# A message pass that applies its first weight after the aggregation

### What does this kernel compute?

```
h = relu(layernorm(x)); x = x + (adj.T @ h) / adj.sum(axis=0)          # pass 0
h = relu(layernorm(x)); x = x + relu((d1 (adj+I) d1) @ h @ W_l1)       # pass 1, "conv1"
h = relu(layernorm(x)); x = x + relu((d2 (adj+I) d2) @ (h @ W_l2 + b)) # pass 2, "conv2"
u = relu(layernorm(x))
for _ in range(3):
    v = mlp(adj @ u, uv_W1..3, uv_b1..3)                               # passes 3, 5, 7
    u = mlp(adj @ v, vu_W1..3, vu_b1..3)                               # passes 4, 6 (the last u is not needed)
return x + v                # mlp: three linear layers, each with a leaky relu
```

### Which lines change?

The rows that the first message pass (now `uv_first`) aggregates are the relu of the normalised rows, without a weight. VectorE writes them straight into `h_next` in the second convolution's tail; the transposes (`turn_norm`), the copy to `cols` (`copy_norm`), the multiplication by the weight and the store from `ps` are gone from that tail, and the relu is part of the split. In the tail of the first message pass ScalarE copies the accumulator to `cols`, TensorE applies the weight in one multiplication of 512 columns for each half, and the bias step reads its result; the steps behind it stand one slot later.

```diff
@@ ScalarE
-                        elif kind == "conv":
+                        elif kind == "conv1":
                             eng.wait_ge(conv_next_ready[h], G - SC + 1)
+                        elif kind == "conv2":
+                            eng.wait_ge(normed[h], norm_turn(G) + 1)
...
-                        split_hi(j, h_next[:, j * TH:(j + 1) * TH, :], ACT.Copy)
+                        split_hi(j, h_next[:, j * TH:(j + 1) * TH, :], ACT.Relu if kind == "conv2" else ACT.Copy)
...
+            def relu_hi(h, G, s):
+
+                eng.wait_ge(normed[h], norm_turn(G) + 1)
+                split_hi(HALVES - 2 + h, rows[:, h, :, :], ACT.Relu)
...
-                    if i == 0:
+                    if not weighed:
+                        eng.wait_ge(first_done[h], mlp_turn(G) + 1)
+                    elif i == 0:
...
+            def mlp_first(*more):
+                return lambda G, s: slots([(3, 3, copy_acc), (6, 7, biased(0, 0, weighed=False)), (10, 13, biased(1, 0)),
+                                           (16, 19, biased(2, 0)), *more], G, s)
...
-                "conv2": conv(d_inv2, (19, 28, store_next(hw_done, conv_turn, conv_next_ready, 1))),
-                "conv2_end": conv_end(d_inv2, (19, 25, tail_hi(hw_done, conv_turn))),
+                "conv2": conv(d_inv2),
+                "conv2_end": conv_end(d_inv2, (15, 21, relu_hi)),
+                "uv_first": mlp_first((22, 25, mlp_store)), "uv_first_end": mlp_first((22, 25, mlp_hi)),
...
@@ VectorE
+            def mlp_first(*more):
+                return lambda G, s: slots([(7, 10, split_rows(0, weighed=False)), (13, 16, split_rows(1)), *more], G, s)
...
-                "conv2": conv(), "conv2_end": conv_end((20, 26, tail_lo)),
+                "conv2": conv(False), "conv2_end": conv_end((18, 24, relu_lo)),
+                "uv_first": mlp_first(), "uv_first_end": mlp_first((22, 25, tail_lo)),
...
@@ TensorE
             def first_uv_weight(h, G, s):
 
-                eng.wait_ge(norm_t_copied[h], G - SC + 1)
-                for q in range(TH):
-                    op = eng.matmul(tail(h, q), cols[:, h, q, :], mw[:, 0, :], start=True, stop=True)
-                op.then_inc(hw_done[h], 1)
+                eng.wait_ge(acc_copied, copies(G, h))
+                eng.matmul(tail(h), mw[:, 0, :], cols[:, h, :, :].rearrange("p q f -> p (q f)"),
+                           start=True, stop=True).then_inc(first_done[h], 1)
...
+            def mlp_first():
+                return lambda G, s: slots([(2, 3, first_uv_weight), (6, 9, layer(1, 0)), (12, 15, layer(2, 0)),
+                                           (18, 21, weigh_v(1))], G, s)
...
-                "conv2": conv(turn, first_uv_weight), "conv2_end": conv_end(turn, first_uv_weight),
+                "conv2": conv(turn), "conv2_end": conv_end(turn),
+                "uv_first": mlp_first(), "uv_first_end": mlp_first(),
```

More of the change, by code:

```diff
@@ L125, in build @@
         mw_split = sem("mw_split")
+        first_done = sems("first_done", 2)
+        first_ready = sems("first_ready", 2)
         rows_split = [sems(f"rows{i}_split", 2) for i in (1, 2)]
@@ L206, in whole_program @@
             between()
-            for p, kind, end in ((1, "conv1", "message_end"), (2, "conv2", "conv1_end"), (3, "uv", "conv2_end"),
-                                 (4, "vu", "uv_end"), (5, "uv", "vu_end"), (6, "vu", "uv_end"), (7, "last", "vu_end")):
+            for p, kind, end in ((1, "conv1", "message_end"), (2, "conv2", "conv1_end"), (3, "uv_first", "conv2_end"),
+                                 (4, "vu", "uv_first_end"), (5, "uv", "vu_end"), (6, "vu", "uv_end"), (7, "last", "vu_end")):
                 base = p * SC
@@ L305, in superchunk @@
                        .then_inc(ring_landed[ring_slot(k)], 16)
-            no_tails = dict.fromkeys(("message", "message_end", "conv1", "conv1_end", "conv2", "conv2_end", "uv", "uv_end",
+            no_tails = dict.fromkeys(("message", "message_end", "conv1", "conv1_end", "conv2", "conv2_end", "uv_first", "uv_first_end",
+                                      "uv", "uv_end",
                                       "vu", "vu_end", "last"), lambda G, s: {}) | {"start0": {}}
@@ L442, in relu_scaled, with biased @@
                 return step
-            def biased(i, kind):
+            def biased(i, kind, weighed=True):
                 def step(h, G, s):
-                    if i == 0:
+                    if not weighed:
+                        eng.wait_ge(first_done[h], mlp_turn(G) + 1)
+                    elif i == 0:
                         eng.wait_ge(pieces_used, (G + 1) * PER)
@@ L454, in step @@
                         op = eng.activation(to[:, h, :, :].rearrange("p q f -> p (q f)"),
-                                            acc(s % 2, h) if i == 0 else tail(h), ACT.Prelu, bias=mb[:, b:b + 1],
+                                            acc(s % 2, h) if i == 0 and weighed else tail(h), ACT.Prelu, bias=mb[:, b:b + 1],
                                             alpha=SLOPE)
-                    op.then_inc(acc_copied if i == 0 else act_ready[i - 1][h], 1)
+                    op.then_inc(first_ready[h] if not weighed else acc_copied if i == 0 else act_ready[i - 1][h], 1)
                 return step
@@ L469, in mlp @@
                                            (15, 18, biased(2, kind)), *more], G, s)
+            def mlp_first(*more):
+                return lambda G, s: slots([(3, 3, copy_acc), (6, 7, biased(0, 0, weighed=False)), (10, 13, biased(1, 0)),
+                                           (16, 19, biased(2, 0)), *more], G, s)
             def conv(d_inv, *more):
-                return lambda G, s: slots([(3, 4, copy_acc), (6, 14, relu_scaled(d_inv)), (15, 24, copy_norm), *more],
-                                          G, s)
+                return lambda G, s: slots([(3, 4, copy_acc), (6, 14, relu_scaled(d_inv)), *more], G, s)
             def conv_end(d_inv, *more):
-                return lambda G, s: slots([(3, 4, copy_acc), (6, 12, relu_scaled(d_inv)), (15, 21, copy_norm), *more],
-                                          G, s)
+                return lambda G, s: slots([(3, 4, copy_acc), (6, 12, relu_scaled(d_inv)), *more], G, s)
             def split_weights_hi():
@@ L483, in split_weights_hi @@
                     eng.activation(mw_hi[:, 2 * kind:2 * kind + 2, :], matrices, ACT.Copy).then_inc(mw_split, 1)
-            conv_turn = lambda G: G - SC
             mlp_store = store_next(v_turned, mlp_turn, next_ready, SC)
@@ L492, in _ @@
                 "message_end": lambda G, s: slots([(16, 23, weighted_hi)], G, s),
-                "conv1": conv(d_inv1, (19, 28, scale_hw(False))),
-                "conv1_end": conv_end(d_inv1, (19, 25, scale_hw(True)), (20, 26, scaled_hi)),
-                "conv2": conv(d_inv2, (19, 28, store_next(hw_done, conv_turn, conv_next_ready, 1))),
-                "conv2_end": conv_end(d_inv2, (19, 25, tail_hi(hw_done, conv_turn))),
+                "conv1": conv(d_inv1, (15, 24, copy_norm), (19, 28, scale_hw(False))),
+                "conv1_end": conv_end(d_inv1, (15, 21, copy_norm), (19, 25, scale_hw(True)), (20, 26, scaled_hi)),
+                "conv2": conv(d_inv2),
+                "conv2_end": conv_end(d_inv2, (15, 21, relu_hi)),
+                "uv_first": mlp_first((22, 25, mlp_store)), "uv_first_end": mlp_first((22, 25, mlp_hi)),
                 "uv": mlp(0, (21, 24, mlp_store)), "uv_end": mlp(0, (21, 24, mlp_hi)),
@@ L500, in _ @@
             }
-            refill = {kind: refilled_hi(of) for kind, of in (("message", "message"), ("conv1", "conv"),
-                                                             ("conv2", "conv"), ("uv", "mlp"), ("vu", "mlp"))}
+            refill = {kind: refilled_hi(of) for kind, of in (("message", "message"), ("conv1", "conv1"),
+                                                             ("conv2", "conv2"), ("uv_first", "mlp"), ("uv", "mlp"),
+                                                             ("vu", "mlp"))}
             def weights_here():
@@ L570, in _, with refilled_lo @@
             start0_norm(0)
-            def refilled_lo(base):
+            def refilled_lo(base, relu=False):
                 return {REFILL[j]: [lambda j=j: split_lo(j, operand_count(base + SC),
-                                                          h_next[:, j * TH:(j + 1) * TH, :])]
+                                                          h_next[:, j * TH:(j + 1) * TH, :], relu)]
                         for j in range(HALVES - 2)}
@@ L580, in end_lo, with relu_lo @@
                 split_lo(HALVES - 2 + h, operand_count(G + 1), rows[:, h, :, :])
+            def relu_lo(h, G, s):
+                split_lo(HALVES - 2 + h, operand_count(G + 1), rows[:, h, :, :], True)
             def tail_lo(h, G, s):
@@ L684, in split_weights_lo, with split_rows @@
                        .then_inc(mw_split, 1)
-            def split_rows(i):
+            def split_rows(i, weighed=True):
```

(31 more changed lines are left out.)

### What did one profiled run look like?

One profiled execution on the slowest core, in us unless ns is written; L12 is line 12 of the kernel. 1 busy time (PEld: TensorE's weight loads), 2 busy tenths in 40 slices (PEclk: granted clock), 3 DMA queues, 4 the chain that ended last, 5 costly groups with the idle time before them and its releaser, 6 DMA issues.

```text
span 1597.2 us, 23042 instructions
## 1 busy us (share of the span) xinstructions
PE 1580.4 (99%) x8268; PEld 1347.5 (84%) x8268; DVE 1267.0 (79%) x1584; ACT 1282.3 (80%) x1605; POOL 130.8 (8%) x117
## 2 busy tenths in 40 slices
PE   7999999999999999999999999999999999999998
PEld 7999996888788887888888888888888888888886
DVE  4202139999999999988988889988898888988986
ACT  6666687788887787788888788888788888888885
POOL 2200121211412203000000000000000000000000
PEclk9999999999999999999999999999999999999999
DMA  9999999998888998989999889898989998989995
GB/s 333 346 326 323 321 319 353 321 321 306 269 308 303 319 307 300 315 304 315 303 310 306 301 301 317 309 305 302 303 303 316 307 308 303 304 302 314 327 325 169
DMA packets 142675, 492.85 MB, mean 309 GB/s; under 512 B 15441, under 2 KB 23633, under 8 KB 142561
## 3 DMA queue, kind: packets, MB, share of 16 engines
q1 hardware_dynamic: 134160, 486.86, 88.7%
q10 hardware_dynamic: 7920, 3.93, 0.8%
q0 software_dynamic: 480, 0.59, 0.1%
HBM read 489.23 MB, written 2.10 MB: 308 GB/s over the span
## 4 chain that ended last, share of the span: by engine, by line
PE 80%; DVE 3%; issue 1%; DMA 1%; POOL 0%; ACT 0%; DVEq 0%
PE ps L869 24%; PE ps L856 24%; PE ps L859 24%; PE ps L941 2%; DVE lo L593 2%; PE ps L924 1%; PE ps L923 1%; PE ps L922 1%; DMA ring<-in_adj_t 1%; POOL ring L799 0%; PE ps L906 0%; PE ps L885 0%; PE ps L899 0%; PE ps L892 0%; DVE rows L536 0%
## 5 line engine op out<-in xcount | busy, mean ns | idle before, releaser
L593 DVE TENSOR_TENSOR lo<-ring,hi 128x1024 fp32r<-128x1024 f32 x784 | 950.2, 1227 | 124.2 <-ACT hi L383 88.2
L383 ACT ACTIVATE hi<-ring 128x1024 fp32r<-128x1024 f32 x784 | 824.3, 1060 | 207.2 <-PE ps L869 176.5
L856 PE MATMUL ps<-hi,h_lo 128*128 128x512 f32 x1792 | 560.3, 394 | 0.3 <-ACT hi L383 0.3
L869 PE MATMUL ps<-lo,h_hi 128*128 128x512 f32 x1792 | 554.9, 391 | 2.5 <-DVE lo L593 1.8
L859 PE MATMUL ps<-hi,h_hi 128*128 128x512 f32 x1792 | 552.6, 390 | 0.0
L869 PEld LDWEIGHTS ps<-lo,h_hi 128*128 128x128 f32 x1792 | 334.0, 188 | 78.8 <-DVE lo L593 10.5
L859 PEld LDWEIGHTS ps<-hi,h_hi 128*128 128x128 f32 x1792 | 336.4, 188 | 70.9
L856 PEld LDWEIGHTS ps<-hi,h_lo 128*128 128x128 f32 x1792 | 330.1, 188 | 64.2 <-ACT hi L383 0.7
L837 PE MATMUL ps<-kept,ring 128*128 128x129 f32 x2048 | 230.3, 276 | 9.0 <-ACT kept L331 9.0
L837 PEld LDWEIGHTS ps<-kept,ring 128*128 128x128 f32 x2048 | 230.2, 193 | 9.0 <-issue 9.0
L366 ACT ACTIVATE hi<-ring 128x1024 fp32r<-128x1024 f32 x128 | 134.9, 1054 | 67.8 <-DMA ring<-in_adj 63.9
(11 more groups left out here) (78 smaller groups left out, 566.2 us busy)
## 6 DMA issues: line engine op xcount, KB each, us to landing
ring<-in_adj_t SPq DMA_DIRECT2D x784, 512.0 KB, 4.9
ring<-in_adj SPq DMA_DIRECT2D x128, 512.0 KB, 5.2
kept<-in_adj_t SPq DMA_DIRECT2D x16, 512.0 KB, 6.8
out<-xs ACTq DMA_DIRECT2D x8, 256.0 KB, 5.0
xs<-in_x ACTq DMA_DIRECT2D x7, 256.0 KB, 6.9
xs<-in_x SPq DMA_DIRECT2D x1, 256.0 KB, 3.7
mw<-in_L_gnn_uv_W POOLq DMA_DIRECT2D x3, 64.0 KB, 5.1
h_next<-in_L_gnn_vu_W POOLq DMA_DIRECT2D x2, 64.0 KB, 5.3
```

The costliest lines, as they stand in the source:

```text
L383: eng.activation(hi[:, k % HI, :], piece_source(k, s, G), ACT.Copy).then_inc(hi_ready, 1)
L593: eng.tensor_tensor(lo[:, k % LO, :], piece_source(k, s, G), hi[:, k % HI, :].bitcast(F32), ALU.subtract).then_inc(lo_ready, 1)
L856: eng.matmul(acc(s % 2, h), b[:, k, :], hi[:, k % HI, h * BANK:(h + 1) * BANK], start=first, stop=False)
L869: op = eng.matmul(acc(s % 2, h), a[:, k, :], lo[:, k % LO, h * BANK:(h + 1) * BANK], start=False, stop=last)
```

### How long did it take before?

| what | value |
|---|---|
| time, median of three runs | 1599.11 us (1598.6 to 1599.48) |
| the profiled execution's own time | 1599.15 us |
| its span in the trace | 1597.2 us |
| TensorE matmuls busy | 1580.4 us (99%) |
| TensorE weight loads busy | 1347.5 us (84%) |
| ScalarE busy | 1282.3 us (80%) |
| VectorE busy | 1267.0 us (79%) |
| granted TensorE clock | 1.00 |
| DMA | 492.85 MB, mean 309 GB/s |

### What was expected?

The prediction took TensorE to bound the kernel where the change acts: 9.7 us removed less 7.0 us added gave 2.7 us gained. It expected 1596.3 us, between 1593.6 and 1598.7 us 8 times in 10.

### Faster or slower?

The edit hardly moved the run time (+0.16%).

| what | before | after |
|---|---|---|
| time, median of 18 runs | 1599.51 us (1597.75 to 1600.08) | 1601.74 us (1600.66 to 1602.88) |
| the profiled execution's own time | 1599.15 us | 1601.37 us |
| span in the trace | 1597.2 us | 1599.5 us |
| matmuls busy | 1580.4 us | 1580.3 us |

The ratio is 1.0016 (95% interval 1.0009 to 1.0023): the change costs 2.2 us. The granted clock is 1.00 on both sides.

The account below looks back on a forecast made before the run.

Parts of the forecast that it names:

- So the sum is TensorE's: Second convolution's and first message pass: TensorE is the bound, so its removed and added work alone sets the time change.
- Eight times 1.21 us is 9.7 us: Second convolution's tail, eight halves: TensorE time saved by removing four transposes and four 128-column multiplications from each.
- a stretch in which VectorE had 36.64 us of work in 40 us: Second convolution's pass: the profiled stretch where TensorE was busy 39.95 us and ScalarE had 33.99 us of work.
- the 1.21 us of the sum: Each half of the second convolution's tail: multiplications holding TensorE 0.80 us plus transposes holding it 0.41 us.
- The added term: First message pass: one 128x512 full float32 multiplication per half, estimated at 0.87 us, eight making 7.0 us.
- the forecast 2.7 us: Whole kernel: net gain of 9.7 us removed less 7.0 us added, some 0.2%.
- the forecast 9.7 us: Second convolution's tail: TensorE time removed over all eight halves, at 1.21 us each.
- the 2.4 us forecast: Each of the four blocks holding the second convolution's tail: TensorE time removed, at 1.21 us for each half.
- The way in which the kernel was to become slower: Message pass: longer chain makes ScalarE late, some 0.9 us at eight halves, 7.2 us, about 1603.5 us; slower by over 0.2%: 0.07.

### Why was the prediction wrong?

The main cause: taking TensorE's transposes and multiplications out of the second convolution's tail bought only 4.4 us, because without them TensorE comes to wait for VectorE, whose own part of that tail, together with GpSimd's identity additions ahead of it, then sets the length of the blocks; the 512-column multiplications put into the first message pass cost their full 7.1 us. With the removal alone the kernel took 1594.65 us, 4.5 us less than before, and the whole change 1601.74 us.

- The step that failed is "So the sum is TensorE's", and with it "Eight times 1.21 us is 9.7 us" as a gain. It rested on a stretch in which VectorE had 36.64 us of work in 40 us, and took what was left for slack. Four blocks of 1024 columns hold that tail, three in the second convolution's pass and the first of the message pass. With TensorE some 2.4 us shorter in a block of 47.7 us, VectorE's 43.4 to 46.2 us of work stand against about 45 us, and that work is not even: the sum into `x`, the statistics and the normalisation of a half fall within six pieces, while the buffers let VectorE run ahead by four at most. Of the four blocks three became 1.4 to 1.7 us shorter and one, which already was as long as VectorE and GpSimd made it (49.12 us), not at all.
- That VectorE has a part in it: with its sum left out and its normalisation done in one operation in that tail, the kernel after fell to 1595.52 us and the kernel before only to 1597.81 us. In the last of the four blocks this is VectorE's relief alone, and in the first nearly so: the last has no identity additions, and in the first ScalarE still waits 2.5 us for GpSimd (3.1 us without the relief); both lost all of TensorE's waits (46.05 to 44.94 us and 45.87 to 44.48 us).
- GpSimd was not in the prediction at all. With its identity additions left out of the second convolution's pass the kernel after took 1597.31 us, 4.4 us less. The first of the four blocks then has no waits left; the last one, which never had such additions, kept its length (45.87 and 45.83 us). In the second and third block the two causes are tied together: one addition of each took 6.20 and 6.50 us, where the shortest took 0.45 us, with VectorE at work almost throughout, and with VectorE relieved none took over 1.34 us. How much of the waits there is VectorE's load alone stays open.
- The size of what was removed was too small: 2.77 us for each block with VectorE relieved, 1.38 us for each half against the 1.21 us of the sum. The sum ended at the start of the next product, but that product is slowed as well (0.55 us to the one behind it instead of 0.45 us); with that the transposes cost 0.46 us and the multiplications 0.90 us.
- The added term was right: 0.87 us estimated for one multiplication, 1.77 us measured for the two of a block, eight of them 7.1 us (7.0 forecast).
- With VectorE relieved on both sides the change gains 2.3 us, near the forecast 2.7 us, and the four blocks differ by 9.6 us, near the forecast 9.7 us. That nearness is in part luck: three blocks gave 2.75 to 2.77 us each, more than the 2.4 us forecast, and the third of the four, where TensorE still idled 0.67 us, only 1.30 us.
- The way in which the kernel was to become slower, a late ScalarE in the message pass's longer chain, did not occur: the four blocks with that chain grow by the multiplications and by nothing else. The measured loss was of another kind, a gain that did not arrive.

### What carries over to other kernels?

Before work is taken off the busiest engine, set the next engine's work in each stage against the stage's length after the cut, not against the one before: 43 to 46 us of VectorE's work, unevenly spread, in blocks that were to fall from 47.7 to about 45 us left between nothing and 1.7 us of that fall. See also what runs ahead of that engine: GpSimd, busy for under 15 us of any block, still held ScalarE and VectorE up. Steps of the bound engine between pieces are also time that the engines feeding it use to catch up; a cut there pays only down to the next engine's lateness. Moving work from a stage with a close second limit into one where the same engine is the only limit can lose even when the work itself shrinks: here 9.7 us or more of TensorE's work became 7.1 us, and the time rose.

### What did the runs show of the hardware?

From the start of the product ahead to that of the second product behind, less the products' own 0.91 us, one multiplication of 128x512 in full float32 costs TensorE 0.88 us and four of 128 columns cost 0.90 us: joining them saves next to nothing.

VectorE and GpSimd slow each other down. Four normalisations of 128x128 on VectorE took 1.10 us without GpSimd at work and 1.58 us beside its identity additions, single ones up to 505 ns where the median is 339 ns; without the additions none took over 342 ns. In turn one addition of 128x128 on GpSimd, 0.45 us at the shortest, took 6.50 us while VectorE worked without a gap on operations that read two tiles (`lo` and `h_lo`), and ended 0.33 us after the last of them. With the lighter tail of VectorE no addition took over 1.34 us; why it got through sooner there is not shown.

The Trainium skill, page "SBUF — State Buffer", section "SBUF: two separate sides", says that VectorE and GpSimd share one pair of ports as an exclusive lock: whichever starts first of a GpSimd operation and a VectorE operation in a 2-port mode, or one with two SBUF inputs beside a GpSimd operation that reads SBUF, holds it for its whole length, and the other waits. The trace agrees in that a normalisation was up to 0.17 us longer beside additions and an addition 6 us longer beside VectorE's two-input operations; that it was the lock no run here shows.
